# Bias tables built by ScalarE's first transfers, and all loads of the neighbourhood layer issued by SyncE

### What does this kernel compute?

```python
def _L0_conv_ref(x, qkv_w, qkv_b, proj_w, proj_b, relative_bias):
    B, C, H, W = x.shape                      # 2, 256, 56, 56
    qkv = jnp.einsum('oc,bchw->bohw', qkv_w, x) + qkv_b[None, :, None, None]
    q, k, v = (qkv[:, :C], qkv[:, C:2 * C], qkv[:, 2 * C:])
    q = q * scale
    ...
    attn = jnp.einsum('bnld,bnldk->bnlk', qh, k_g)
    bias = jnp.transpose(relative_bias[bias_idx], (2, 0, 1))
    attn = attn + bias[None]
    out = jnp.einsum('bnlk,bnlkd->bnld', attn, v_g)
    ...
x = x + _L0_conv_ref(_gn(x), ...)             # _gn: group normalisation, 32 groups
t = t + _L1_attn_ref(_ln_t(t), ...)
t = t + _L1_ffn_ref(_ln_t(t), ...)
```

### What does the change do?

The first block and its barrier are gone. ScalarE issues the 35 table transfers as its first instructions, with no wait behind them; the two identities are loaded by SyncE inside the layer, and TensorE waits for them only ahead of the output projection. In the layer, ScalarE issues nothing: the vb loads stand in SyncE's stream behind x, group, wqkv and qkb, and the strip and border loads stand at its end, behind a wait for the tables (which in image 1 is already satisfied). ScalarE waits for eps (set by GpSimd) and goes to the square root. Sizes and numbers of transfers inside the tables and the borders are the same; the identities are loaded once for each image.

```diff
         const_set = sem("const_set")
 
 
-        with nc.Block() as block:
-            tables_out = sem("tables_out")
-            @block.gpsimd
-            def _(pool):
-                pool.memset(eps[:], EPS).then_inc(const_set, 1)
-            @block.sync
-            def _(sp):
-                sp.dma_start(ident[:], ident_in).then_inc(const_in, 16)
-                sp.dma_start(ident_b[:], ident_b_in).then_inc(const_in, 16)
-                line, row = (2 * WS - 1) * HEADS, 2 * EDGE * HEADS
+        tables_out = sem("tables_out")
+        nc.gpsimd.memset(eps[:], EPS).then_inc(const_set, 1)
+        line, row = (2 * WS - 1) * HEADS, 2 * EDGE * HEADS
+        for k in range(3):
+            src = bass.AP(rel_bias.tensor, HALF * line + HALF * HEADS, [[line, WS], [HEADS, WS], [1, HEADS]])
+            nc.scalar.dma_start(bias_rows[k * K2:(k + 1) * K2, :].rearrange("(a b) h -> a b h", a=WS), src).then_inc(tables_out, 16)
+        for side, base in ((0, TB_AT), (1, 0)):
+            for e in range(EDGE):
                 for k in range(3):
...
-                        sp.dma_start(dst, src).then_inc(tables_out, 16)
-                sp.wait_ge(tables_out, 16 * (3 + 6 * EDGE + 2 + len(CORNER_TILES) * EDGE))
-                sp.wait_ge(const_in, 32)
+                    src = bass.AP(rel_bias.tensor, (side * (HALF + 1) + e) * line + HALF * HEADS, [[line, WS], [HEADS, WS], [1, HEADS]])
+                    at = (base + k * K2) * row + (side * EDGE + e) * HEADS
+                    nc.scalar.dma_start(bass.AP(tb_rows.tensor, at, [[WS * row, WS], [row, WS], [1, HEADS]]), src).then_inc(tables_out, 16)
+        for side in range(2):
+            src = bass.AP(rel_bias.tensor, HALF * line + side * (HALF + 1) * HEADS, [[line, WS], [HEADS, WS], [1, EDGE * HEADS]])
+            dst = bass.AP(lr_rows.tensor, side * EDGE * HEADS, [[WS * row, WS], [row, WS], [1, EDGE * HEADS]])
+            nc.scalar.dma_start(dst, src).then_inc(tables_out, 16)
+        row = len(CORNER_TILES) * CORNER * HEADS
+        for k in range(len(CORNER_TILES)):
+            for a in range(EDGE):
+                src = bass.AP(rel_bias.tensor, (k // 2 * (HALF + 1) + a) * line + k % 2 * (HALF + 1) * HEADS,
+                              [[line, WS], [HEADS, WS], [1, EDGE * HEADS]])
+                dst = bass.AP(corner_rows.tensor, (k * CORNER + a * EDGE) * HEADS, [[WS * row, WS], [row, WS], [1, EDGE * HEADS]])
+                nc.scalar.dma_start(dst, src).then_inc(tables_out, 16)
+        TABLES = 16 * (3 + 6 * EDGE + 2 + len(CORNER_TILES) * EDGE)
 
         args = dict(nc=nc, sem=sem, ps=ps, ident=ident, ident_b=ident_b, eps=eps, wide=wide, stats=stats)
         first = len(sems)
@@ -220,7 +208,8 @@
             with nc.sbuf_tensor("tiles", [128, NT, CH], F32) as tiles:
                 neighbourhood_layer(image, tiles=tiles, x=x, qkv0_t=qkv0_t, qkv0_b=qkv0_b, proj0_t=proj0_t, proj0_b=proj0_b,
                                     group_in=group_in, nmask_in=nmask_in, bias_rows=bias_rows, tb_rows=tb_rows,
-                                    lr_rows=lr_rows, corner_rows=corner_rows, **args)
+                                    lr_rows=lr_rows, corner_rows=corner_rows, ident_in=ident_in, ident_b_in=ident_b_in,
+                                    const_set=const_set, const_in=const_in, tables_out=tables_out, tables=TABLES, **args)
                 project_qkv(tiles=tiles, exp_scale=exp_scale, w_qkv=w_qkv, b_qkv=b_qkv, parts=parts,
                             stream_rows=stream_rows, v1_rows=v1_rows, **args)
             causal_attention(banks=banks, exp_scale=exp_scale, v1_rows=v1_rows, parts=parts, causal_q_in=causal_q_in,
@@ -257,7 +246,8 @@
 
 
 def neighbourhood_layer(image, nc, sem, ps, ident, ident_b, eps, wide, stats, tiles, x, qkv0_t, qkv0_b,
-                        proj0_t, proj0_b, group_in, nmask_in, bias_rows, tb_rows, lr_rows, corner_rows):
+                        proj0_t, proj0_b, group_in, nmask_in, bias_rows, tb_rows, lr_rows, corner_rows,
+                        ident_in, ident_b_in, const_set, const_in, tables_out, tables):
 
     ITEMS = CC * NT
     NV = 6
@@ -340,13 +330,45 @@
             sp.dma_start(wqkv[:], qkv0_t.rearrange("(c p) o -> p c o", p=128)).then_inc(w_in, 16)
             with nc.allow_non_contiguous_dma(reason="a bias by channel"):
                 sp.dma_start(qkb[:], qkv0_b[0:2 * CH].rearrange("(c p) -> p c", p=128)).then_inc(w_in, 16)
+            sp.wait_ge(rows_clear, 1)
+            row = qkv0_b[2 * CH:3 * CH].rearrange("(a c) -> a c", a=1)
+            for k in range(3):
+                sp.dma_start(vb[32 * k:32 * k + 1, :], row).then_inc(vb_in, 16)
             sp.dma_start(pb_row[0:PT, :], proj0_b.rearrange("(a c) -> a c", a=1).broadcast_to([PT, CH])).then_inc(w_in, 16)
             sp.dma_start(wproj[:], proj0_t.rearrange("(c p) o -> p c o", p=128)).then_inc(w_in, 16)
 
+            sp.dma_start(ident[:], ident_in).then_inc(const_in, 16)
+            sp.dma_start(ident_b[:], ident_b_in).then_inc(const_in, 16)
+            sp.dma_start(nmask[0:PT, :], nmask_in).then_inc(tab_in, 16)
+            sp.wait_ge(tables_out, tables)
             for half in range(2):
                 src = bass.AP(bias_rows.tensor, half * HEADS, [[HEADS, SIDE], [1, STRIP * HEADS]])
                 sp.dma_start(strip[half * SIDE:(half + 1) * SIDE].rearrange("p a b -> p (a b)"), src).then_inc(tab_in, 16)
-            sp.dma_start(nmask[0:PT, :], nmask_in).then_inc(tab_in, 16)
+            sp.wait_ge(tables_clear, 3)
+            row = 2 * EDGE * HEADS
+            for half in range(2):
+                src = bass.AP(tb_rows.tensor, (TB_AT + half) * row, [[row, SIDE], [2 * row, NT], [1, row]])
+                sp.dma_start(border_bias[half * SIDE:(half + 1) * SIDE, :, 0:2 * EDGE, :].rearrange("p a x h -> p a (x h)"),
+                              src).then_inc(border_in, 16)
+            for side in range(2):
+                cols = slice(WS + EDGE * side, WS + EDGE * (side + 1))
+                of = side * EDGE * HEADS
+                every = bass.AP(lr_rows.tensor, of, [[row, K2], [0, WS], [1, EDGE * HEADS]])
+                one = bass.AP(lr_rows.tensor, of, [[row, K2], [1, EDGE * HEADS]])
+                for b in range(WS - 1):
+                    top = SIDE - WS - side - b
+                    lane = top % 2 * SIDE + b + side
+                    to = border_bias[lane:lane + K2, top // 2 - 18:top // 2 + 1, cols, :]
+                    to = bass.AP(to.tensor, to.offset, [list(to.ap[0]), [3 * XB * HEADS, WS], [1, EDGE * HEADS]])
+                    sp.dma_start(to, every).then_inc(border_in, 16)
+                lane, tile = ((0, 0), (SIDE + WS, NT - 1))[side]
+                sp.dma_start(border_bias[lane:lane + K2, tile, cols, :].rearrange("p x h -> p (x h)"), one).then_inc(border_in, 16)
+                lane = (SIDE + WS - 1, WS)[side]
+                sp.dma_start(second[lane:lane + K2, side, 0:EDGE, :].rearrange("p x h -> p (x h)"), one).then_inc(border_in, 16)
+            for k, lane in enumerate((0, 1, SIDE + WS - 1, SIDE + WS)):
+                src = bass.AP(corner_rows.tensor, k * CORNER * HEADS, [[NC * CORNER * HEADS, K2], [1, CORNER * HEADS]])
+                sp.dma_start(corner_bias[lane:lane + K2, k].rearrange("p x h -> p (x h)"), src).then_inc(border_in, 16)
 
             sp.wait_ge(s_ready, ITEMS)
             for c in range(CC):
@@ -383,36 +405,7 @@
 
         @block.scalar
         def _(act):
-            act.wait_ge(rows_clear, 1)
-            row = qkv0_b[2 * CH:3 * CH].rearrange("(a c) -> a c", a=1)
-            for k in range(3):
-                act.dma_start(vb[32 * k:32 * k + 1, :], row).then_inc(vb_in, 16)
-            act.wait_ge(tables_clear, 3)
-            row = 2 * EDGE * HEADS
-            for half in range(2):
...
-                act.dma_start(corner_bias[lane:lane + K2, k].rearrange("p x h -> p (x h)"), src).then_inc(border_in, 16)
+            act.wait_ge(const_set, 1)
             act.wait_ge(gv_ready, 1)
             act.activation(std[:], spread[:], ACT.Sqrt, bias=eps[:, 0:1]).then_inc(std_done, 1)
             for c in range(CC):
@@ -670,6 +663,7 @@
             pe.wait_ge(border_placed, 7 * CC)
             pe.wait_ge(placed, CC)
             pe.wait_ge(xres_in, 16 * CC)
+            pe.wait_ge(const_in, 32)
             for i in range(NT):
                 if i >= 4:
                     pe.wait_ge(p_done, i - 3)
```

### What did one profiled run look like?

How to read it: one execution, slowest core, us unless ns; L and a number is a source line. 1 busy time by engine, 2 the same in 40 slices (tenths; PEclk the granted TensorE clock), 3 DMA queues, 4 the chain that set the end, 5 groups by cost and what they waited for, 6 DMA issues and landing times. The chain is left out here.

```text
span 2577.1 us, 73259 instructions
## 1 busy us (share of the span) xinstructions
PE 2252.5 (87%) x31853; PEld 1330.8 (52%) x31853; DVE 1651.2 (64%) x2452; ACT 1216.3 (47%) x2218; POOL 1031.3 (40%) x628
## 2 busy tenths in 40 slices
PE   0899896999899974699886999999987499999999
PEld 0555653555555564355644555555556255555554
DVE  1667576998689534466576899689805755555554
ACT  0121113787677831112013687677752455555554
POOL 1458001777567853186200577567765000000000
PEclk9999897999999986799997999999987699999999
DMA  4000226310010034200127311010023532332230
GB/s 118 1 1 9 106 81 168 83 48 24 24 26 16 8 89 146 44 2 1 51 66 211 101 50 33 17 33 16 11 51 114 165 100 61 91 101 74 77 94 15
DMA packets 168736, 162.92 MB, mean 63 GB/s; under 512 B 47348, under 2 KB 165906, under 8 KB 167154
## 3 DMA queue, kind: packets, MB, share of 16 engines
q1 hardware_dynamic: 146274, 151.79, 19.9%
q10 hardware_dynamic: 22132, 6.36, 1.3%
HBM read 112.25 MB, written 45.65 MB: 61 GB/s over the span
## 5 line engine op out<-in xcount | busy, mean ns | idle before, releaser
L1216 ACT ACTIVATE probs<-banks 128x512 f32<-128x512 f32 (+1 forms) x1300 | 707.7, 580 | 207.7 <-PE banks L1303 142.5
L1170 POOL TENSOR_TENSOR pairs<-probs 128x1024 f32<-128x1024 f32 (+1 forms) x288 | 654.8, 2281 | 302.4 <-ACT probs L1216 224.1
L1228 DVE TENSOR_REDUCE top<-banks 128x3 f32<-128x1536 f32 (+5 forms) x364 | 576.4, 1584 | 161.1 <-PE banks L1282 86.5
L1303 PE MATMUL banks<-q_terms,k_terms 97*32 97x256 f16 (+2 forms) x11552 | 482.6, 264 | 22.5 <-issue 14.3
L1322 PE MATMUL banks<-probs,values 128*32 128x256 f32 (+2 forms) x5792 | 408.3, 361 | 12.0 <-issue 8.9
L1303 PEld LDWEIGHTS banks<-q_terms,k_terms 97*32 97x32 f16 x11552 | 244.7, 97 | 227.8 <-ACT probs L1216 109.7
L376 POOL TENSOR_TENSOR scores<-biased,nmask 112x1008 f32<-112x1008 f32 x112 | 235.3, 2104 | 193.7 <-DVE biased L505 137.7
L1831 PE MATMUL banks<-xs,w_sb 128*128 128x448 f16 x1344 | 275.2, 355 | 8.0 <-DVE xs L1759 5.3
L1853 PE MATMUL banks<-hid,w_sb 128*128 128x448 f16 x1344 | 272.4, 353 | 0.0
L1229 DVE TENSOR_REDUCE top<-banks 128x1 f32<-128x512 f32 (+5 forms) x364 | 226.4, 622 | 0.0
L1771 DVE SCALAR_TENSOR_TENSOR weighed<-gel,up_h,comb_b 128x896 f32<-128x896 f32 x112 | 128.9, 1151 | 144.6 <-ACT gel L1666 144.3
(11 more groups left out here) (191 smaller groups left out, 2557.8 us busy)
## 6 DMA issues: line engine op xcount, KB each, us to landing
comb_b<-comb_rows SPq DMA_DIRECT2D x14, 1792.0 KB
parts<-split SPq DMA_DIRECT2D x56, 224.0 KB, 3.2
q_terms<-parts SPq DMA_DIRECT2D x144, 64.0 KB
wide<-in_x SPq DMA_DIRECT2D x4, 1568.0 KB, 8.4
keys<-in_x SPq DMA_DIRECT2D x4, 1568.0 KB, 8.4
stream_rows<-tiles SPq DMA_DIRECT2D x2, 3136.0 KB, 12.8
v_rows<-v_tile SPq DMA_DIRECT2D x56, 112.0 KB, 3.1
tiles_again<-stream_rows SPq DMA_DIRECT2D x14, 448.0 KB, 9.9
```

Source lines behind the costliest of these rows:

```text
L1170: pool.tensor_tensor(pairs[:, n % PAIRS, :, 0:w], probs[:, step % STEPS, :, 0:w], probs[:, (step + 1) % STEPS, :, 0:w], ALU.add).then_inc( ...
L1216: act.activation(probs[0:keys, step % STEPS, h:h + heads, at:w], scores_at(ps[ST[slot[u] % len(ST)]], s, j, heads), ACT.Exp, scale=rate).t ...
L1228: dve.tensor_reduce(top[0:rows, r % 2, 0:HC - 1, kb], banks[0:rows, TRIO:TRIO + HC - 1, 0:w], AX.X, ALU.max).then_inc(max_done, 1)
L1303: mm = pe.matmul(bank[lane:lane + 32, col + at:col + w], k_terms[c][:, h + k, 128 * tile + lane:128 * tile + lane + 32], q_terms[:, b, h + ...
```

### How long did it take before?

| | before |
|---|---|
| time, median of 3 runs | 2576.44 us (2574.01 to 2577.94) |
| profiled execution | 2578.86 us |
| its span | 2577.1 us |
| mean granted TensorE clock | 0.937 of full |
| busy: PE, DVE, ACT, POOL | 2252.5, 1651.2, 1216.3, 1031.3 us |
| first loads of x issued, image 0 and 1 | 30.46 us, 1016.25 us |
| pb_row's load issued, image 1 | 1019.77 us |

### Did it help?

The kernel now needs 1.7% less time.

| | before | changed |
|---|---|---|
| time, median | 2575.23 us (2570.84 to 2577.94, 4 runs) | 2530.84 us (2529.95 to 2536.13, 4 runs) |
| ratio, 95% interval | | 0.9829 [0.9813, 0.9846] |
| span of the profiled execution | 2577.1 us | 2529.0 us |
| mean granted TensorE clock in it | 0.937 | 0.945 |

The kernel became faster by 1.71%: 44.0 us, with an interval of 39.7 to 48.2 (the bounds of the ratio times 2575.23).

A forecast was written before the change was run, and what follows sets the result against it. The prediction held that each image's head waits on ScalarE, which issues border loads before normalisation's square root. Gains of 32 us (image 0) and 5.7 us (image 1) sum to 37.7 us, so 2538.7; it predicted 2539 us, 2528 to 2552.

The forecast's parts named there:

- The square root starts near 29 in image 0: Image 0, normalisation: with ScalarE's table issues ending near 28.5, the square root starts near 29 instead of 63.7, 34.7 us earlier.
- The border loads land near 62, when VectorE wants them at 59.4: Image 0: border loads wait for tables (about 30.5), need some 30 us on SyncE; image 0 gains about 32 us.
- vb behind x in SyncE's queue delays the statistics of image 1 by 8 us: Image 1: VectorE's statistics begin near 1033 instead of 1024.8, leaving 5.7 us of the 13.7 us gain.
- The way to the other side, a lower granted clock: TensorE's work: mean clock 0.92 instead of 0.937 over 2252 us costs about 42 us, ending near 2581; slower given 0.02.
- 32 + 5.7 = 37.7 us: Whole kernel: gains of about 32 us in image 0 and 5.7 us in image 1, giving 2538.7 us.

### Why was the prediction right, and where its sum was off?

The prediction was 2539 us, 2528 to 2552: a gain of 37.7 us. Measured were 2530.84 us, a gain of 44.0 us [39.7 to 48.2], inside the range and near its lower end. The mechanism was right; two terms of the sum were too small.

**The cause.** The measured gain is the earlier square root of the neighbourhood layer's normalisation, on which all its projections wait. Its table load on ScalarE moved from 63.67 to 28.93 us in image 0, and in image 1 from 33.0 to 25.4 us after the layer's start. The first VectorE operation behind its wait for the bias loads came 34.6 us earlier in image 0 and, counted from the layer's start, 7.5 us earlier in image 1; together 42.1 us. A second profile of the kernel before gives 36.0 + 7.4 = 43.4 us for the same two stages, and its span is 43.1 us longer than the changed kernel's.

**Both parts of the change were needed.** With the border loads alone put back on ScalarE the kernel took 2554.92 us, 24.1 us more than the changed kernel's 2530.84; with the block for the tables and its wait alone put back it took 2558.35 us, 27.5 us more. At the square root of image 0, tables without a block and a wait give 20.2 us alone (63.67 to 43.43), the freed ScalarE 8.3 us alone (63.67 to 55.33), and both 34.7 us, more than the sum: each alone leaves the other in the way.

**"The square root starts near 29 in image 0": right.** It started at 28.93. The 35 table issues on ScalarE, over at 28.77, set it, not x: with VectorE's work on the value bias vb moved out of the way the spread was ready at 18.8 us instead of 26.6, and the table load still started only at 29.54. That the spread would be ready in time the prediction did not work out; the margin was 2.2 us.

**"The border loads land near 62, when VectorE wants them at 59.4": wrong, and the mis-sized term of the sum.** The prediction gave SyncE some 30 us for the 22 border issues, which is what ScalarE had taken, and so took 2.6 us off the 34.7 by which the square root comes earlier. (Begun at 30.5, they would end at 60.5; what makes 62 of that it does not say.) SyncE's 22 issues took 12.8 us, from 31.02 to 43.85, VectorE did not wait for them, and the gain was 34.6 us instead of 32. The length of an issue was read as belonging to the instruction; in these runs it goes with what else is in transfer. The same 22 issues took 30.1 us in the kernel before, beside the loads of x, weights, strip and mask; 12.8 us from SyncE in the changed kernel, some 20 us after x, the weights and the mask had been issued; and 13.1 us from ScalarE with the border loads put back there (30.23 to 43.35). In image 1 of the changed kernel SyncE issues them close behind the large loads, and there they took 23.6 us (993.09 to 1016.70). In image 1 of the kernel with the border loads back on ScalarE, beside the large loads, the first eight of them took 24.0 us, where they had taken 7.4 in image 0; the transfer engines moved 274 GB/s in the one stretch and 141 GB/s in the other. Who issues makes little difference, and when makes much. In the Trainium skill, the page "DMA: Bandwidth & Descriptors" (section "Issuing engines are not separate DMA queues") says that transfers begun by several engines run on the same DMA engines, and that the time to start one is usually small beside the transfer. The first agrees with these rows: loads issued by SyncE drew out the issues of ScalarE. The second is not borne out by the eight issues that held ScalarE for 24.0 us, and the measurement decides; how long their own transfers took no trace here shows.

**"vb behind x in SyncE's queue delays the statistics of image 1 by 8 us": right in kind, a little too large.** VectorE prepares vb, three loads of 1 KB, ahead of its statistics of x. In image 1 these started 15.0 us after the layer did, against 8.7 before: 6.3 us later. Two parts make this up. Behind x, group, wqkv and qkb in SyncE's stream vb was issued 3.8 us after the layer's start, where ScalarE had issued it 0.4 us after: 3.4 us. And from its issue to its first reader it took 9.5 us (986.06 to 995.53), where it had taken 6.5 (1016.46 to 1022.99): 2.9 us. The prediction had the time of the issue right and took the landing from another load, pb_row (a bias of 112 KB), whose 11.9 us were 2.4 too many; with 9.5 its own sum gives the 6.3. With VectorE's five operations on vb moved behind the normalisation the square root of image 1 came 6.4 us earlier, at 19.0 us after the layer's start, and that of image 0 no earlier; so vb's wait cost image 1 that much. (The whole kernel then took 2525.98 us, which its spread does not separate from 2530.84.) The image's gain was 7.5 us and not 5.7. Its border loads were issued by 1016.70, before VectorE wanted them at 1038.64, as predicted. The same page of the Trainium skill (section "Queues, rings and completion order") says that SyncE and ScalarE each have a queue row of their own, that a DMA engine takes turns between the rows with work, and that within a ring descriptors are consumed in order. The 6.5 us in ScalarE's row and the 9.5 us in SyncE's are as that would have it, but no run here separates the row from the later time of the issue.

**The way to the other side, a lower granted clock, did not happen.** The prediction allowed for a mean of 0.92. It was 0.945 in the changed kernel's profile and 0.938 to 0.947 over its four runs, and 0.937 to 0.945 over nine runs of the kernel before. The first profile of the kernel before had 0.937; a second one had 0.944 and was 5 us shorter (2572.1 against 2577.1). So the 6.0 us by which the first two profiles differ more than the two stages do are of the size by which two executions of one kernel differ, and are not shown to be an effect of the change: 5.6 of them lie in one stage of image 1 that the change does not touch, and that took 623.3 us in one profile of the kernel before and 616.4 in the other, at a granted clock of 0.97 and 0.98 in most of it.

So the sum of 32 + 5.7 = 37.7 us should have been 34.6 + 7.5 = 42.1. Both errors lay on the same side. The larger one came from taking the length of the issues from a moment when other large transfers were under way. For the landing of vb that is likely but not shown: pb_row itself landed in 11.9 us before, with the border issues beside it, and in 8.0 us in the changed kernel, where they follow it (medians of two).

### What carries over to other kernels?

An engine that issues transfers ahead of its first arithmetic holds whoever needs that arithmetic for as long as the issuing takes; look for a small operation on the critical chain (here a 0.3 us square root) whose releaser the profile gives as "issue". When transfers move to another queue, ask of each one what now stands ahead of it there: three loads of 1 KB that VectorE read first in its program put the square root of image 1 back by 6.4 us. Don't carry an issue's duration over to a new place unless the same transfers are under way there: the same 22 issues took from 12.8 to 30.1 us here. And a difference between two single profiles in untouched code should be set against a second profile of the same kernel before it is called an effect.

### What was not expected of the hardware?

With the border loads back on ScalarE the same eight issues, from the same engine in the same kernel, took 7.4 us in image 0, long after x, the weights and the mask had been issued, and 24.0 us in image 1, beside them. And two executions of one unchanged kernel took 506.6 and 499.7 us for the same 500 us stage, at a granted clock of 0.97 and 0.98 in it.
